# Accumulating weight loads moved around the norms' roots, and a barrier that SyncE joins without waiting for its stores

## The edit

SyncE no longer waits for the stores of the rows ahead of the barrier; GpSimd waits for them after the barrier, ahead of the loads of the last expert. In the last turn, GpSimd's loads `load_low(11, 20)` no longer stand in one piece behind both bias additions: six of them stand before the bias additions, three between the third norm's roots of the two groups, and two of the late ones behind these roots. The rest, formerly eight, is six.

```diff
@@ SyncE
             for b in range(B):
                 for g in range(GB):
                     store_split(b, g)
-            sp.wait_ge(d_stored, 16 * GB * B)
             stage_end(sp, END_3)
@@ GpSimd
                         pool.wait_ge(c_acc, TB * B)
                         for n in range(EARLY, E - 1):
                             load_high(n)
-                        d_rsqrt(y, 0, 1)
-                        add_bias(y, 0)
-                        d_rsqrt(y, 1, 1)
-                        add_bias(y, 1)
-                        load_low(11, EARLY * EBLK)
+                        for g in range(GB):
+                            d_rsqrt(y, g, 1)
+                        load_low(11, 17)
+                        for g in range(GB):
+                            add_bias(y, g)
+                        d_rsqrt(y, 0, 2)
+                        load_low(17, EARLY * EBLK)
+                        d_rsqrt(y, 1, 2)
+                        load_low(EARLY * EBLK, EARLY * EBLK + 2)
                     else:
...
-                    for g in range(GB):
-                        d_rsqrt(y, g, 2)
                     if not last_turn:
+                        for g in range(GB):
+                            d_rsqrt(y, g, 2)
                         load_low(0, 4)
                     for g in range(GB):
                         d_rsqrt(y, g, 3)
                     if not last_turn:
                         load_low(4, 11)
-            load_low(EARLY * EBLK, EARLY * EBLK + LATE)
+            load_low(EARLY * EBLK + 2, EARLY * EBLK + LATE)

             pool.sem_inc(stage_done, 1)
             wait_alone(pool, stage_done, 5 * END_3)
...
             pool.affine_select(out=strictly_lower[:], in_=strictly_lower[:], compare_op=ALU.is_gt, fill=0.0,
                                base=0, pattern=[[1, P]], channel_multiplier=-1).then_inc(r_const, 1)
+
+            pool.wait_ge(d_stored, 16 * GB * B)
             load_high(E - 1)
             load_low((E - 1) * EBLK, E * EBLK)
```

## The computation

```python
x = x + tanh(g_xattn[0]) * L0_xattn(layernorm(x), ctx, W, b)
x = x + tanh(g_ffn[0]) * L0_ffn(layernorm(x), ...)
x = x + tanh(g_xattn[1]) * L1_xattn(layernorm(x), ctx, Wk1 ... beta)
x = x + tanh(g_ffn[1]) * L1_ffn(layernorm(x), Wg, bg, W1, b1, W2, b2)

def L1_xattn(inputs, ctx, ...):
    att = attention(inputs, inputs, inputs, Wk1, Wq1, Wv1, use_mask=True)
    norm = layer_norm(att + inputs, gamma, beta)
    att2 = attention(ctx, ctx, att, Wk2, Wq2, Wv2, use_mask=False)
    norm2 = layer_norm(att2 + norm, gamma, beta)
    ff = leaky_relu(norm2 @ F1 + f1b, 0.2) @ F2 + f2b
    return relu(layer_norm(ff + norm2, gamma, beta))

def L1_ffn(x, ...):     # 8 experts, the best 2 for each row
    gate = softmax(x @ Wg + bg); top, idx = top_k(gate, 2); top = top / (sum(top) + 1e-8)
    return sum over experts e of (gelu(x @ W1[e] + b1[e]) @ W2[e] + b2[e]) * weight of e in the row
```

## Where the time went without the edit

| | |
|---|---|
| time, three executions | 714.3, 718.22, 720.2 us (median 718.22) |
| the profiled execution, its own time | 720.6 us |
| its span in the profile | 718.9 us |
| mean granted TensorE clock | 0.846 of full speed |
| busy: PE, DVE, ACT, POOL | 563.7, 451.2, 309.9, 263.5 us |
| software DMA queue (GpSimd's) | 31.36 MB |
| hardware DMA queue (SyncE's) | 15.12 MB |
| chain that ended last | PE 56%, DVE 20%, ACT 7%, DMA 3%, POOL 2% |

### One profiled run, no edit

How to read it: one execution, slowest core, us unless ns; L and a number is a source line. 1 busy time by engine, 2 the same in 40 slices (tenths; PEclk the granted TensorE clock), 3 DMA queues, 4 the chain that set the end, 5 groups by cost and what they waited for, 6 DMA issues and landing times.

```text
span 718.9 us, 13701 instructions
## 1 busy us (share of the span) xinstructions
PE 563.7 (78%) x4135; PEld 399.1 (56%) x4136; DVE 451.2 (63%) x1194; ACT 309.9 (43%) x645; POOL 263.5 (37%) x275
## 2 busy tenths in 40 slices
PE   4867784698599688998847145789999999999990
PEld 3755143253366455575625143577777777877760
DVE  4698599644676398268696838636555656555550
ACT  2666685275743233335544413034434343434330
POOL 2252533110310146006357273214544454565421
PEclk9879557588799979999859555589999999999996
DMA  8600800000000029806987889802232322222324
GB/s 269 219 1 1 117 1 0 1 0 1 0 1 1 0 33 195 125 1 64 155 120 100 89 136 118 190 17 47 46 46 45 44 44 44 44 44 44 44 31 131
DMA packets 48019, 46.99 MB, mean 65 GB/s; under 512 B 6022, under 2 KB 42090, under 8 KB 47947
## 3 DMA queue, kind: packets, MB, share of 16 engines
q0 software_dynamic: 33216, 31.36, 32.5%
q1 hardware_dynamic: 14763, 15.12, 6.7%
HBM read 49.66 MB, written 11.47 MB: 85 GB/s over the span
## 4 chain that ended last, share of the span: by engine, by line
PE 56%; DVE 20%; ACT 7%; issue 4%; DVEq 4%; DMA 3%; POOL 2%; ACTq 1%; SPq 0%; POOLq 0%
PE ps L2236 15%; PE ps L1770 13%; PE ps L2244 9%; PE ps L2246 5%; PE ps L2021 3%; DVE stats L1172 2%; DVE EWS L1324 2%; PE ps L1957 2%; DVE EWS L1326 2%; DVE EWS L1315 1%; POOL EWS L608 1%; DVE acc L1412 1%; PE ps L2220 1%; DMA split_rows<-EWS 1%; PE ps L1953 1%
## 5 line engine op out<-in xcount | busy, mean ns | idle before, releaser
L2236 PE MATMUL ps<-xT,EWS 128*128 128x128 bf16 x1872 | 159.2, 223 | 5.6 <-DVE xT L1681 4.3
L2236 PEld LDWEIGHTS ps<-xT,EWS 128*128 x1872 | 132.5, 99 | 43.1 <-issue 8.0
L1151 ACT ACTIVATE hid<-ps,expert_b 128x128 f32<-128x128 f32 x312 | 84.6, 382 | 109.7 <-PE ps L2236 109.6
L2244 PE MATMUL ps<-EWS,hid 128*128 x312 | 118.5, 382 | 2.0 <-DVE hid L1700 1.6
L772 POOL DMA_INDIRECT sum_rows<-rows_out,dst_now x39 | 69.9, 1794 | 113.6 <-DVE src_now L1691 79.8
L2246 PE MATMUL ps<-EWS,hid 128*128 x312 | 85.5, 274 | 0.0
L1681 DVE COPY xT<-ps 128x512 bf16<-128x512 bf16 x39 | 16.5, 423 | 78.3 <-PE ps L2220 78.3
L594 POOL TENSOR_SCALAR rstd<-moments 128x4 f32<-128x4 f32 x28 | 11.6, 413 | 119.3 <-DVEq L1176 119.0
L763 POOL DMA_INDIRECT rows_in<-split_rows,src_now x39 | 41.3, 1058 | 33.2 <-DVE src_now L1691 22.6
L1700 DVE TENSOR_TENSOR hid<-hid 128x1024 bf16<-128x1024 f32 x39 | 48.0, 1230 | 3.9 <-issue 1.4
L649 POOL TENSOR_SCALAR EWS<-EWS 128x1024 bf16<-128x1024 f32 x16 | 17.5, 1095 | 83.6 <-ACT EWS L939 75.9
(11 more groups left out here) (275 smaller groups left out, 1120.6 us busy)
## 6 DMA issues: line engine op xcount, KB each, us to landing
EWS<-in_L_ffn_W_dram POOLq DMA_DIRECT2D x64, 256.0 KB, 9.1
res<-in_x_dram SPq DMA_DIRECT2D x4, 512.0 KB, 7.9
res<-EWS POOLq DMA_DIRECT2D x4, 512.0 KB, 9.7
acc<-f2b_s POOLq DMA_DIRECT2D x4, 512.0 KB, 8.0
split_rows<-EWS SPq DMA_DIRECT2D x4, 512.0 KB, 9.0
sum_rows<-res SPq DMA_DIRECT2D x4, 512.0 KB, 4.4
EWS<-in_L_ffn_w_dram SPq DMA_DIRECT2D x1, 1024.0 KB, 9.1
stage_in<-in_L_ffn_w_dram SPq DMA_DIRECT2D x1, 1024.0 KB, 11.2
```

The source lines that it names most:

```text
L1151: last = act.activation(hid[:, v, m * P:(m + 1) * P], bank(2 + 2 * v + m // 4)[:, (m % 4) * P:(m % 4 + 1) * P], ACT.Gelu_apprx_tanh, bias= ...
L2236: last = pe.matmul(dst, lhsT, rhs, start=(n == 0), stop=(n == len(terms) - 1))
L2244: pe.matmul(at, hid16[:, v, 0, m, :], expert_w2_at(EWS, e, m, 2, DC, H, D), start=(m == 0), stop=False)
```

## On the chip

Run time went up by 1.1%.

The changed kernel takes 726.03 us (median; 724.74 to 726.28, 4 runs) against 718.66 us of the kernel before in the same runs. The ratio is 1.0108 with a 95% interval of 1.0077 to 1.0139: 1.1% slower, about 7.4 us.

What follows compares the result with a forecast made beforehand. The tail was taken as a chain of small steps waiting on each other. Removing two waits alone gave about -9 us, but late biases (+8.8, about +1) end the tail 10 us later, the next stage +5 us: 723 us, 716 to 729.

Steps and rivals of the forecast that it cites:

- the likeliest case: Whole kernel: 723 us, with a chance of 0.67 for a time within 1% of the kernel before.
- The bias lands near 398.5 us, and the third norm starts 8.8 us late: Tail of the last attention turn: bias behind six loads' data; norm near 405.5 us instead of 396.77, +8.8 us.
- The other group loses about 1 us more: Same tail: the other group's leaky relu and product start late too, about +1 us.
- The barrier gives its wait back: Barrier behind the tail: VectorE's 4.67 us wait for SyncE's stores goes; next stage starts at 434 instead of 428.72 us.
- The last expert's loads keep about their old distance: Behind the barrier: these loads follow the stores and keep about their old distance from the next stage's start.
- The rival of the prediction: Bias lands 5.9 us after issue, at 392.6 us; norm 3 us late, barrier gives 4.67, 716 us; no separate chance.
- the wait ahead of the third norm: Tail: VectorE's 4.27 us wait, with nine loads holding GpSimd before the root, looked removable.

## Afterwards

### Why the prediction was right, and where it was too small

The kernel took 726.03 us (ratio 1.0108, 1.0077 to 1.0139) where 723 us, 716 to 729, had been predicted, with 0.67 for "within 1%" and 0.26 for "slower by over 1%". The side and the range hold; the likeliest case was 3 us too low, and the measured time lies just beyond 1%.

**The main cause is that the two accumulating bias additions were put behind six accumulating weight loads in GpSimd's DMA queue.** VectorE cannot begin the feed-forward addition without the bias, and it stood 15.91 us for it. With the two bias additions moved back ahead of the loads and everything else as changed, the kernel took 712.56 us, ratio 0.9936 (0.9907 to 0.9966), which by the two ratios is 1.7% or 12.4 us less than with the change. With two loads ahead of them instead of six it took 717.22 us, ratio 0.9994. The additions landed 5.9, 9.5 and 16.3 us after their issue with 0, 2 and 6 loads ahead.

VectorE went on at 397.48 us. Without the change it would have started at 385.28 us, which is 383.8 us in the time of the profile after. This delay of 13.7 us has two parts, a later issue and a longer landing. The trace records the issue of the first bias addition from 382.12 us, while the issue of the six loads is recorded until 384.82 us. Had the addition landed 5.9 us after its recorded issue, VectorE could have gone on at 388.0 us: 4.2 us of the delay are the later issue and 9.5 us the longer landing. If the addition is taken to be issued only when the loads' issue ends, the parts are 6.9 and 6.8 us; that is an estimate. The issue rows of the additions themselves last 4.0 to 4.6 us instead of 1.3, so some of the longer landing may be GpSimd's issuing. But two and six loads ahead differ by 8.3 us in VectorE's start and by only 4.4 us in the issue of the loads.

**Step by step.**

- "The bias lands near 398.5 us, and the third norm starts 8.8 us late." Right. VectorE could go on at 397.48 us, which is 398.9 us in the time of the profile before (there the tail begins 1.46 us later), and the norm started 8.43 us late. The estimate took 2.1 us for a load from the rate of 121 GB/s in the saturated stretch; the runs with two and with six loads ahead differ by 8.3 us for four loads, 2.1 us each. Two details came out otherwise and nearly cancelled. The first addition's issue was foreseen for 386.7 us, at 1.19 us for each load, and is recorded at 382.12 us, 383.6 us in the time of the profile before; its landing took the longer. And the norm did not wait for the root: the root was ready at 402.21 us, but VectorE was busy until 403.65 us with centring the first group and with the second group's leaky relu. From the landing to the norm it took 6.3 us instead of the 7 foreseen.
- "The other group loses about 1 us more." This is the term of the sum that was too small. The second group's feed-forward addition ended 11.62 us late, so it lost 3.2 us beyond the first group. VectorE's program has the second group's leaky relu behind the first group's addition. Before, the product that follows it (3.72 us) ran while VectorE waited for the root; now the root was there at once and VectorE waited 2.18 and 1.10 us for the product. And the product itself took 5.65 us instead of 3.72. TensorE had stood idle for 14.84 us ahead of it. The granted clock was 1.00 (2.4 GHz) from 384 to 392 us, 0.62 from 392 to 400 us, while TensorE did nothing, and 0.52 from 400 to 408 us, nearly its lower level of 1.2 GHz. The prediction had no term for a slower product. Another 0.8 us was lost in the last normalisation of the tail, whose four instructions took 2.19 us instead of 1.38. Together the last logits are 12.43 us late, where 10 had been predicted.
- "The barrier gives its wait back." Right: 4.67 us became 0.24. With that wait alone moved into GpSimd's stream and the old order of loads, the kernel took 712.36 us, ratio 0.9918 (0.988 to 0.9957). With the new order alone and the wait left where it was, it took 734.72 us, ratio 1.0251 (1.0207 to 1.0296). The stage behind the barrier started 8.0 us late in the changed kernel, 12.43 less the 4.43; 5 had been predicted.
- "The last expert's loads keep about their old distance." This did not hold, but cost nothing. They began at 441.81 us, 6.6 us behind the start of the next stage, instead of 1.7 us behind it. TensorE's first work on gathered rows was held up equally long, 1.43 us, in both profiles. About 1 us of the loss was given back in the first expert tiles, so that the span ended 7.06 us later. The sum of the prediction had nothing for this.

**The rival of the prediction** had the bias addition land 5.9 us after its issue whatever stood ahead of it, for 716 us. The measured landing of 16.3 us rules it out, and so does the run with two loads ahead, at 9.5 us. The Trainium skill, DMA: Bandwidth & Descriptors, section "Two DMAs through the same engine are not ordered", says that within one queue of one DMA engine descriptors start in order, though nothing orders when their writes finish. The traces agree with the first half, with landings of 5.9, 9.5 and 16.3 us for 0, 2 and 6 loads ahead; no run here tests the second.

**Removing the wait ahead of the third norm showed no gain in the time.** With the biases back ahead of the loads and the rest of the new order kept, VectorE's stall before the third norm was 1.19 us instead of 4.27 and the last logits came 2.1 us sooner than before. But the time was 712.56 us (ratio 0.9936, 0.9907 to 0.9966), and with the old order and the same barrier 712.36 us (0.9918, 0.988 to 0.9957). These intervals are too wide to rule out a gain of 2 us. In one profiled execution of each, counted from the second group's addition of the attention, the spans end at 336.88 and 336.86 us.

These two traces show where the 2.1 us went. TensorE's first work on gathered rows began 81.56 us behind that addition with the biases ahead, and 84.31 us behind it with only the barrier changed; its fourth row of transposes of gathered rows began at 102.68 and 101.98 us. In the kernel before these times are 87.96 and 109.37 us. So the kernel with the biases ahead kept its distance from the kernel before, and the one with only the barrier changed gained another 3.7 us in these tiles. There TensorE waited less for VectorE's copies (0.78 and 1.43 us ahead of the first and the third block of products, instead of 1.86 and 2.21 us), and its granted clock did not fall back: it was 1.00 from 468 to 472 us, and 0.67 with the biases ahead. The first fence is from the kernel with the biases ahead, the second from the one with only the barrier changed. The last but one row of each is the same six matmuls of an early tile, 96.8 and 97.4 us behind the addition; the last row is a stretch, with the granted clock as its third number from the end.

```profile
454.88 1.01 PE L2224 MATMUL ps<-ident,rows_in 128*128 128x128 bf16 x8 [1.43 <-issue]
457.76 5.09 PE L2240 MATMUL ps<-xT,EWS 128*128 128x128 bf16 x48 [1.86 <-DVE xT L1685]
...
470.10 0.85 PE L2240 MATMUL ps<-xT,EWS 128*128 128x128 bf16 x6
...
468.00:472.00 4.00, 2.87 (x21) 2.28 (x23) 2.77 (x7) 0.78 (x4) 1.93 (x1) 0.67 0.01 2
```

```profile
457.95 1.01 PE L2220 MATMUL ps<-ident,rows_in 128*128 128x128 bf16 x8 [2.20 <-DMA rows_in<-split_rows,src_now]
459.74 4.30 PE L2236 MATMUL ps<-xT,EWS 128*128 128x128 bf16 x48 [0.78 <-DVE xT L1681]
...
471.00 0.50 PE L2236 MATMUL ps<-xT,EWS 128*128 128x128 bf16 x6
...
468.00:472.00 4.00, 2.38 (x32) 1.95 (x32) 3.21 (x8) 2.17 (x8) 1.07 (x1) 1.00 0.01 3
```

Why the waits were shorter and the clock stayed up there was not isolated by a run of its own, and one execution of each cannot tell whether it is so every time.

### What to carry to other kernels

A DMA that an engine is waiting for was paid here from its place in the queue, and not from its issue alone. Before bulk loads are moved to an earlier gap, look for an urgent transfer behind them in the same queue. Its delay, counted from the first load's issue, grew by what one load takes when the queue is full, times the number of loads ahead (2.1 us for 256 KB here). A wait at a barrier that is for memory and not for data of the next stage can be moved to the first instruction that touches the memory; here that change alone gave 0.8%. The trace shows 4.4 us of gain at the barrier; what came behind it was not isolated. When one chain step is delayed, check what it had been hiding: a product that ran beside a stall comes into the open when the stall moves.

### What was not expected of the hardware

- A product that follows 14.84 us of idle TensorE took 5.65 us against 3.72 us; with two loads ahead it took 6.35 us after an idle time of only 5.33 us, with the granted clock at 0.68 from 392 to 400 us.
- The last four normalising instructions of VectorE took 2.19 us instead of 1.38 in the changed kernel and in the three other kernels with the new order of loads (wholly or in part), and 1.38 us with the barrier alone. The first fence is from the changed kernel's timeline, the second from that of the kernel with the barrier alone.

```profile
426.11 7.08 POOL L607 DMA_DIRECT2D EWS<-in_L_ffn_W_dram  x6
426.19 2.19 DVE L1185 TENSOR_SCALAR acc<-res,moments,rstd 128x256 f32<-128x256 f32 x4 [1.18 <-POOL rstd L595]
```

```profile
415.04 8.90 POOL L607 DMA_DIRECT2D EWS<-in_L_ffn_W_dram  x8
...
415.12 1.38 DVE L1180 TENSOR_SCALAR acc<-res,moments,rstd 128x256 f32<-128x256 f32 x4 [1.18 <-POOL rstd L595]
```

  GpSimd begins to issue weight loads 0.08 us ahead of them in both, so the issue of loads as such does not explain it. This stays open.
- With the new order alone, the stores ahead of the barrier held VectorE for 6.88 us instead of 4.67. Why they took longer was not tried.
